# Starting an expert loop on full tiles during dispatch, and an unsplit fp32 shared expert

## The diff under test

The loop's table is now made in two parts. The first is made after the third group has been counted, and holds the first 48 full tiles; the second holds all other tiles. The loop waits for three groups to be dispatched, runs tiles 0 to 47, and waits for the last group and the padding rows ahead of tile 48. The padding is stored after the first twelve tile loads. The tile outputs have a ring of twelve rows of buffers instead of four. The shared expert and the router's logits take fp32 operands in one product each, and their splits are gone. The second expert weights are split in another order and partly earlier. The last stage gives each partition four neighbouring token rows of a group instead of rows 128 apart. Below is the core of the diff.

```diff
-        rows = allocator(over)("rows", [P, 2, G, ROW])
+        tokens = allocator(over)("tokens", [P, U, ROW])
         over.close()
-        tokens = sb("tokens", [P, U, ROW])
+        rows = [sb("rows_0", [P, G, ROW])]
+        sb("tokens_rest", [P, U - G, ROW])
+        rows.append(sb("rows_1", [P, G, ROW]))
         token_ids = tokens[:, :, :].bitcast(u32)
         pad_rows = sb("pad_rows", [P, ROW])
-        xTh2, xTl2 = sb("xTh", [P, 2, KC * GT], f32r), sb("xTl", [P, 2, KC * GT], f32r)
-        xTh, xTl = xTh2[:, 0, :], xTl2[:, 0, :]
+        over = ExitStack()
+        xTh, xTl = allocator(over)("xTh", [P, KC * 2 * P], f32r), allocator(over)("xTl", [P, KC * 2 * P], f32r)
+        over.close()
+        x2T = [sb("x2T_0", [P, KC * GT])]
+        over = ExitStack()
+        y_rings = [allocator(over)("y_over_x2T", [P, G, D])]
+        over.close()
+        x2T.append(sb("x2T_1", [P, KC * GT]))
         y = sb("y", [P, G, D])
+        y_rings += [sb("y_more", [P, G, D]), y]
...
-        def slot_tiles(eng, step, turn=None, drain=DRAIN):
+        def slot_tiles(eng, step, turn=None, drain=DRAIN, before_late=None):
 
 
             turn = turn or (lambda i: None)
@@ -233,13 +233,20 @@
             for k in range(U):
                 step(k, k, 0, regs)
             end = ST // U
-            with eng.Fori(1, end) as i:
-                regs = turn(i)
-                for k in range(U):
-                    step(i * U + k, k, i, regs)
+            for a, b in (((1, EARLY // U), (EARLY // U, end)) if before_late else ((1, end),)):
+                with eng.Fori(a, b) as i:
+                    regs = turn(i)
+                    for k in range(U):
+                        step(i * U + k, k, i, regs)
+                if b < end:
+                    before_late()
             regs = turn(end)
             for k in range(ST - end * U + drain):
                 step(end * U + k, k, end, regs)
+
+        def y_row(k):
+
+            return y_rings[k // G][:, k % G, :]
...
-            sp.wait_ge(pad_at_made, 1)
-            pad_regs = [sp.alloc_register(f"pad_at_{e}") for e in range(E)]
-            sp.load(pad_regs, pad_at[0:1, 0:E])
-            for e in range(E):
-                at = bass.RuntimeValue.of_register_unchecked(pad_regs[e], min_val=0, max_val=E * CAP)
-                sp.dma_start(slots[bass.ds(at, P), :], pad_rows[:, :]).then_inc(pads_stored, 16)
-            store_shared(3, 0)
-            store_shared(3, 1)
 
 
             sp.wait_ge(table_read, 1)
-            for k in range(2):
-                sp.wait_ge(dispatched[k], NDISP * NGRP // 2)
-            sp.wait_ge(pads_stored, 16 * (5 + E))
+            sp.wait_ge(dispatched[0], NDISP * 2)
+            sp.wait_ge(dispatched[1], NDISP)
 
             def step(j, k, i, at):
                 static = isinstance(j, int)
@@ -388,21 +379,38 @@
                     return
                 if not static or j >= U:
 
-                    sp.wait_ge(scattered[k % RY], (i * (U // RY) + k // RY - U // RY + 1) * 16)
+                    sp.wait_ge(scattered[k], i * 16)
                 sp.dma_start(tokens[:, k, :], slots[bass.ds(at[k], P), :]).then_inc(loaded[k], 16)
-
-            slot_tiles(sp, step, lambda i: turn_values(sp, i, 0, 1, E * CAP))
-
-            for k in range(RY):
-                sp.wait_ge(scattered[k], 16 * len(range(k, ST, RY)))
+                if static and j == U - 1:
+                    store_shared(3, 0)
+                    store_shared(3, 1)
+                    store_pads()
+
+            def store_pads():
+                sp.wait_ge(pad_at_made, 1)
+                pad_regs = [sp.alloc_register(f"pad_at_{e}") for e in range(E)]
+                sp.load(pad_regs, pad_at[0:1, 0:E])
+                for e in range(E):
+                    at = bass.RuntimeValue.of_register_unchecked(pad_regs[e], min_val=0, max_val=E * CAP)
+                    sp.dma_start(slots[bass.ds(at, P), :], pad_rows[:, :]).then_inc(pads_stored, 16)
+
+            def all_rows_placed():
+
+                sp.wait_ge(dispatched[1], NDISP * 2)
+                sp.wait_ge(pads_stored, 16 * (5 + E))
+
+            slot_tiles(sp, step, lambda i: turn_values(sp, i, 0, 1, E * CAP), before_late=all_rows_placed)
+
+            for k in range(U):
+                sp.wait_ge(scattered[k], 16 * len(range(k, ST, U)))
             for g in range(NGRP):
                 for a in range(3):
                     sp.dma_start(part[:, g, a, :, :],
-                                 sums[a][g * GT:(g + 1) * GT, :].rearrange("(t p) d -> p t d", p=P)
+                                 sums[a][g * GT:(g + 1) * GT, :].rearrange("(p t) d -> p t d", p=P)
                                  ).then_inc(parts_in[g], 16)
             for g in range(NGRP):
                 sp.wait_ge(summed, g + 1)
-                sp.dma_start(out[g * GT:(g + 1) * GT, :].rearrange("(t p) d -> p t d", p=P),
+                sp.dma_start(out[g * GT:(g + 1) * GT, :].rearrange("(p t) d -> p t d", p=P),
                              part[:, g, 0, :, :]).then_inc(out_stored, 16)
...
-                pe.wait_ge(xTl_made, 2 * g + 2)
-                for t in range(G):
-                    for n, (a, c) in enumerate((a[:, g % 2, :], c) for a in (xTh2, xTl2) for c in range(KC)):
-                        end = nc.tensor.matmul(logit_ps(g)[:, t, :, :], a[:, c * GT + t * P:c * GT + (t + 1) * P],
-                                               gate_parts_r[:, c, :, :], start=n == 0, stop=n == 2 * KC - 1)
+                for h in range(2):
+                    pe.wait_ge(x2T_made[h], g + 1)
+                    for t in (2 * h, 2 * h + 1):
+                        for c in range(KC):
+                            end = nc.tensor.matmul(logit_ps(g)[:, t, :],
+                                                   x2T[g % 2][:, c * GT + t * P:c * GT + (t + 1) * P],
+                                                   gate_w_in[:, c, :], start=c == 0, stop=c == KC - 1)
                 end.then_inc(logits_done, 1)
...
-                        end = split_product(dst[0:r, :], W1sh[:, k, a], W1sl[:, k, a], xTh2[:, g % 2, tok],
-                                            xTl2[:, g % 2, tok],
-                                            k == 0, k == KC - 1)
+                        end = nc.tensor.matmul(dst[0:r, :], W1s[:, k, a], x2T[g % 2][:, tok],
+                                               start=k == 0, stop=k == KC - 1)
...
-                    end = split_product(outs_ps[h][:, t, :], hsh[0:r, c1, tok], hsl[0:r, c1, tok],
-                                        W2sh[0:r, c1, :], W2sl[0:r, c1, :], c1 == 0, c1 == SC - 1)
+                    end = nc.tensor.matmul(outs_ps[h][:, t, :], hid_s[0:r, c1, tok], W2s[0:r, c1, :],
+                                           start=c1 == 0, stop=c1 == SC - 1)
...
+                if static and j == 0:
+                    pe.wait_ge(s_out_made, 2 * NGRP)
...
-            pe.wait_ge(s_out_made, 2 * NGRP)
...
-            for m in range(14, 17):
-                high(m)
-            shared_high(n, 0)
+            high(14)
+            high(15)
             shared_tanh(n, 1)
-            high(17)
-            high(18)
-            shared_high(n, 1)
+            high2(0)
             shared_tanh(n, 2)
-            shared_high(n, 2)
+            act.wait_ge(x2_stored, 16 * NGRP)
+            high2(1)
             act.wait_ge(table_turned, 1)
-            nc.scalar.copy(tile_table[:, :, :], table_ps[:, :, 0:SW]).then_inc(table_read, 1)
-            act.wait_ge(x2_stored, 16 * NGRP)
-            for q in range(2):
-                high2(q)
+            nc.scalar.copy(tile_table[:, :, 0:EARLY], table_ps[:, 0:2, 0:EARLY])
+            nc.scalar.copy(tile_table[:, :, EARLY:SW], table_ps[:, 2:4, 0:SW - EARLY]).then_inc(table_read, 1)
+            high2(2)
             shared_out(n, 0)
             shared_out(n, 1)
-            for q in range(2, E // Q2):
-                high2(q)
+            high2(3)
...
-                    k2 = (k - 2) % RY
                     act.wait_ge(c_down_done, j - 1)
-
-                    wait(act, scattered[k2], (i * (U // RY) + (k - 2) // RY) * 16)
-                    nc.scalar.copy(y[:, k2, :], y_ps[:, k % 2, 0:D]).then_inc(c_y_made, 1)
-
-            act.wait_ge(shared_stored[0], 16 * NGRP)
-            act.wait_ge(shared_stored[1], 16 * NGRP)
+                    if static and j - 2 == 2 * G:
+                        for h in range(2):
+                            act.wait_ge(shared_stored[h], 16 * NGRP)
+                    nc.scalar.copy(y_row((k - 2) % U), y_ps[:, k % 2, 0:D]).then_inc(c_y_made, 1)
...
+            def early_table():
+
+                tiles_over(full, 1, ALU.is_ge)
+                prefix_of(full)
                 nc.vector.tensor_scalar(passed, prefix[:, 0, 8:], const[:, C_ID1:C_ID1 + 1], None, ALU.is_lt)
-                chained(nc.vector.tensor_scalar(skip, tiles_of[:, :], -float(P), float(CAP), ALU.mult, ALU.add))
```

(170 more changed lines are left out.)

96 lines of the change are left out of this document (28 added, 68 removed).

## The program it belongs to

```python
def _L0_ffn_ref(x, gate_w, w1, w2, shared_w1, shared_w2):
    H, I, E, TOP_K = (256, 176, 16, 6)          # shared: IS = 352
    shared_out = _silu_and_mul(xf @ shared_w1.T) @ shared_w2.T
    logits = xf @ gate_w.T
    probs = softmax(logits)
    routing_weights, selected = top_k(probs, TOP_K)
    combine = zeros((T, E)).at[arange(T)[:, None], selected].add(routing_weights)
    gate_up = einsum('th,eoh->teo', xf, w1)
    act = _silu_and_mul(gate_up)
    moe_out = einsum('te,tei,ehi->th', combine, act, w2)
    return moe_out + shared_out
x = x + tanh(g_xattn[0]) * _L0_xattn_ref(_layernorm(x), ctx_2048, mask)
x = x + tanh(g_ffn[0]) * _L0_ffn_ref(_layernorm(x), ...)
```

## The kernel as it stood

| what | value |
|---|---|
| time, median of 3 runs | 466.56 us (465.1 to 467.38) |
| span of the profiled execution | 462.5 us |
| mean granted TensorE clock | 0.873 |
| TensorE busy | 349.8 us |
| VectorE busy | 318.2 us |
| ScalarE busy | 207.8 us |
| GpSimd busy | 276.9 us |
| GpSimd, indirect stores of rows to `slots` (96) | 105.6 us busy, 1.10 us each |
| GpSimd, indirect additions of tiles to the sums (111) | 1.54 us each |
| SyncE's wait for the last of the stores to `slots` | 22.6 us |

### Its profile

One profiled execution on the slowest core, in us unless ns is written; L12 is line 12 of the kernel. 1 busy time (PEld: TensorE's weight loads), 2 busy tenths in 40 slices (PEclk: granted clock), 3 DMA queues, 4 the chain that ended last, 5 costly groups with the idle time before them and its releaser, 6 DMA issues.

```text
span 462.5 us, 9343 instructions
## 1 busy us (share of the span) xinstructions
PE 349.8 (76%) x2239; PEld 322.3 (70%) x2240; DVE 318.2 (69%) x1010; ACT 207.8 (45%) x580; POOL 276.9 (60%) x211
## 2 busy tenths in 40 slices
PE   1869759789697600899989899898989899898100
PEld 1657658587584500798989899898989899897000
DVE  4875996887848740487868878787878778786044
ACT  1541426346314610365656556565656566565000
POOL 0000777777777885086767767676768767676300
PEclk9985968959857865799999999999999999999655
DMA  7589357954899822567887878687787878775698
GB/s 242 178 271 371 140 177 258 289 196 151 165 263 346 290 97 97 155 102 128 135 137 120 142 119 137 114 142 131 119 147 124 132 122 137 120 118 59 125 347 298
DMA packets 66202, 80.26 MB, mean 174 GB/s; under 512 B 6786, under 2 KB 60164, under 8 KB 66182
## 3 DMA queue, kind: packets, MB, share of 16 engines
q1 hardware_dynamic: 45590, 51.30, 37.1%
q0 software_dynamic: 20592, 28.72, 36.6%
HBM read 40.00 MB, written 39.99 MB: 173 GB/s over the span
## 4 chain that ended last, share of the span: by engine, by line
PE 56%; POOL 14%; issue 12%; DVE 8%; DMA 4%; SPq 3%; ACT 2%; POOLq 1%; DVEq 0%; ACTq 0%
POOL slots L1136 14%; PE bank L414 9%; PE bank L416 9%; PE bank L415 9%; PE bank L586 6%; PE bank L624 3%; PE bank L627 3%; PE bank L628 3%; PE bank L625 3%; PE bank L626 3%; SPq L400 3%; PE bank L611 3%; PE bank L612 3%; DMA part<-sum_z 2%; PE bank L470 2%
## 5 line engine op out<-in xcount | busy, mean ns | idle before, releaser
L1136 POOL DMA_INDIRECT slots<-rows,place_ids x96 | 105.6, 1100 | 75.7 <-issue 75.4
L414 PE MATMUL bank<-W1h,xTh 128*128 x222 | 82.0, 369 | 0.6 <-DVE xTl L1087 0.6
L1152 POOL DMA_INDIRECT sum_x<-y,tokens x37 | 57.1, 1542 | 32.9 <-DMA sum_y<-y,tokens 15.2
L1152 POOL DMA_INDIRECT sum_y<-y,tokens x37 | 57.0, 1542 | 29.9 <-ACT y L799 18.0
L586 PE MATMUL bank<-const,tokens 128*128 128x128 f32 x222 | 43.4, 278 | 38.1 <-DMA tokens<-slots 26.9
L416 PE MATMUL bank<-W1h,xTl 128*128 x222 | 72.2, 325 | 0.0
L415 PE MATMUL bank<-W1l,xTh 128*128 x222 | 71.9, 324 | 0.0
L1087 DVE TENSOR_TENSOR xTl<-bank,xTh 128x256 fp32r<-128x256 f32 x111 | 47.1, 425 | 34.2 <-ACT xTh L779 31.2
L1152 POOL DMA_INDIRECT sum_z<-y,tokens x37 | 57.0, 1541 | 17.1 <-DMA sum_x<-y,tokens 11.2
L788 ACT ACTIVATE gated<-bank 128x176 f32<-128x176 f32 x111 | 35.3, 318 | 61.9 <-PE bank L416 61.9
L779 ACT CAST xTh<-bank 128x256 fp32r<-128x256 f32 x111 | 41.9, 378 | 35.0 <-PE bank L586 34.8
(11 more groups left out here) (151 smaller groups left out, 840.4 us busy)
## 6 DMA issues: line engine op xcount, KB each, us to landing
tokens<-slots SPq DMA_DIRECT2D x111, 144.0 KB, 2.5
raw<-in_w SPq DMA_DIRECT2D x16, 352.0 KB, 5.4
slots<-pad_rows SPq DMA_DIRECT2D x17, 144.0 KB, 6.1
x_in<-in_x SPq DMA_DIRECT2D x4, 512.0 KB, 6.0
ctxT_in<-in_ctx_t SPq DMA_DIRECT2D x4, 512.0 KB, 5.0
ctx_in<-in_ctx_n SPq DMA_DIRECT2D x4, 512.0 KB, 4.1
sum_x<-x_in SPq DMA_DIRECT2D x4, 512.0 KB, 3.6
sum_z<-pad_rows SPq DMA_DIRECT2D x1, 2048.0 KB, 9.9
```

Source lines behind the costliest of these rows:

```text
L414: nc.tensor.matmul(dst, lh, rh, start=start, stop=False)
L1136: nc.gpsimd.indirect_dma_start(out=slots, out_offset=bass.IndirectOffsetOnAxis(ap=place_ids[:, g % 2, t, r:r + 1], axis=0), in_=rows[:, g ...
L1152: nc.gpsimd.indirect_dma_start(out=sums[k % 3], out_offset=bass.IndirectOffsetOnAxis(ap=token_ids[:, k, IDC:IDC + 1], axis=0), in_=y[:, k ...
```

## A guess before measuring

GpSimd's one-after-another indirect stores were taken to bound the kernel around the change. 466.6 less 18 (early start), 3 (earlier dispatch) and 4 (last stage) gave about 441 us, less 2 for the clock 439, range 427 to 453.

## Measured

Run time went down by 5.8%.

The changed kernel takes 438.96 us (median of 4 runs, 437.58 to 440.2) beside 465.83 us (median of 4 runs, 464.53 to 467.38) for the kernel before. The ratio is 0.942, 95% interval 0.938 to 0.947: 26.9 us less. The two profiled executions have spans of 436.7 and 462.5 us, 25.8 us apart.

What follows compares the result with a forecast made beforehand.

Steps and rivals of the forecast that it cites:

- the last dispatch, and not compute, bounds the stretch before the loop: Before the expert loop: GpSimd issues 96 indirect stores one after another, and the loop waits for the last.
- The gain of the early start: Expert loop: begins after three groups are dispatched, first tile some 16 to 24 us earlier, counted as 18 us.
- The range for the new start: Start of the expert loop: 160 to 168 us, when the work that ends last was put to finish.
- What bounds the start: Before the loop: the last group's shared expert and the split of the second weights end last, at 160 to 168 us.
- A stall of perhaps 3 us at the end of the ring of twelve output rows: Early loop: first outputs wait in twelve rows until GpSimd ends dispatch near 180 us; TensorE stalls perhaps 3 us.
- GpSimd works off its backlog: Loop after dispatch: a scatter costs GpSimd 1.54 us plus issue, under the tile's 2.1 us or so, so the backlog drains.
- The way to 470 us: Last group's routing 10 us later, GpSimd's scatters pace the loop at 2.3 us a tile; slower had chance 0.04.
- The cost of fp32 on TensorE: Shared expert and router: 512-column product 0.95 to 1.2 us, 4 to 6 us a group, last group's shown at loop start.
- The first dispatch 3 us earlier: Start of dispatch: VectorE and ScalarE lose their splits, so it may begin 3 us earlier, worth 2 to 3 us.
- The last stage: Tail of 27 us: pieces of 4 KB instead of 1 KB issue faster and save about 4 us.
- A warmer start of TensorE's clock: TensorE's clock: some warmer start, worth 2 us, taking the forecast from about 441 to 439 us.

Runs made afterwards that it cites:

- second reading: The changed kernel with its loop's first load also meant to wait for half of the last group's stores to be issued, though nothing was delayed: 437.65 us.

## Looking back

### Why the prediction was right

The main cause: the expert loop no longer waits for the last group's rows, and works through most of its first twelve tiles while GpSimd still dispatches that group. With that alone undone (the first load held until all groups were dispatched) the kernel took 461.24 us instead of 438.96, so 22.3 of the 26.9 us gained are its work.

The predicted time, 439 us, was met within 0.1 us. The mechanism was right; that closeness is luck: the terms (18 us for the early start, 3 for an earlier dispatch, 4 for the last stage, 2 for the clock) erred in both directions and cancelled.

- That the last dispatch, and not compute, bounds the stretch before the loop: right. GpSimd's last store begins at 178.9 us instead of 180.8, hardly earlier; what changed is that TensorE no longer waits for it.
- The gain of the early start, put at 18 us: mis-sized. The last tile's output is made 24.5 us earlier by the trace, and 22.3 us come back when the early start is undone. The range for the new start, 160 to 168 us, held at its edge (160.4; 161.4, 161.7 and 163.7 us in the three other traces in which nothing held the first load back). But the forecast took it from the old load of the first tile, at 184.3 us, and so had the loop 16 to 24 us earlier. The old first product started at 188.3 us: on the same footing it was 20 to 28 us, and came out as 27.9.
- What bounds the start, put down to the last shared expert and the split of the second weights: right for the second part. The shared expert was done by 155 us, and TensorE waited 5.05 us for VectorE, whose subtractions for the second weights stand ahead of the loop's first one in its program; 2.06 us of that VectorE itself waited for ScalarE's copy of those weights. But the start is not the tight limit: 5.4 us later cost 0.3 us (439.29 us), 14.8 us later cost 9.2 (448.16).
- A stall of perhaps 3 us at the end of the ring of twelve output rows: right in size and place, 3.5 us ahead of tile 12, but nine outputs were made by then. What was missing was a token buffer for tile 12, which the landing of the first scatter freed.
- GpSimd works off its backlog and TensorE sets the pace after that: right. Scatters are issued 1.85 us apart and tiles are turned 2.00 us apart, and after tile 12 TensorE waits for no load. With six tiles ahead instead of twelve the kernel took 453.4 us. When the start came 14.8 us later but the first scatter only 3.9, it lost 9.2. The way to 470 us, routing pushed 10 us later and a scatter chain of 2.3 us a tile, did not come: the last group's dispatch was not later at all.
- The cost of fp32 on TensorE, 0.95 to 1.2 us for 512 columns and showing in the start of the loop: too high, and its place was wrong. A product took 0.88 us at a granted clock of 1.00, against 0.70 for three passes; four times the 0.23 us of one pass would be 0.93, already below the range. TensorE finished the shared expert not later but earlier, at 155.0 us instead of 159.6 (155.0 to 158.2 in the seven traces with fp32 products). It waited for VectorE's hidden values for 2.8 us there instead of 5.3, and from 140 to 160 us its granted clock was 0.91 instead of 0.74; which of the two did how much was not run.
- The first dispatch 3 us earlier: half of it at most. It begins at 45.6 us instead of 47.2, and the last store 1.8 us earlier. But in the six other kernels with the same instructions up to there it begins between 45.6 and 47.2 us, beside one trace of the kernel before, so a gain is not shown.
- The last stage, put at 4 us less: mis-sized. With its rows 128 apart again the kernel took 441.16 us, 2.2 more, and the traces show 27.3 against 24.7 us. Issue became much cheaper (the later loads took 1.3 to 2.0 us each to issue, and now mostly 0.44), but 8.4 MB still have to move. They moved at 305 GB/s before and 336 after, and that sets the stretch.
- A warmer start of TensorE's clock, put at 2 us: not seen. In both kernels the products follow each other mostly 0.29 us apart for the first 3.23 us of the loop, and 0.16 us apart soon after, so the start at the lower level cost the same before and after.

The two parts that were undone one at a time give 22.3 and 2.2 us. The 2.4 us left (26.9 less both) would belong to the fp32 operands, the freed engines and the other order of the splits together, which no run took apart; that is hardly more than the 1.3 us between two readings of the changed kernel. The ring of twelve was not run by itself either: it is part of what lets the early start work.

### What to carry to other kernels

When a loop waits for the last of a slow producer, look for the inputs that are complete already (here the full tiles of three groups), and give the loop as many buffers, for inputs and for outputs, as it can fill in that time. The gain is then about the smaller of the buffers' worth of work and the time waited. Here these were twelve tiles at 2.0 us, 24 us, against 27.9 us; the last output came 24.5 us earlier, and 22.3 us came back with the early start undone: the buffers were tight, and a start 5.4 us later cost 0.3 us. Find which of the two is tight before moving the start further. A change of number format that adds passes on one engine need not make its stage end later, if it takes work off two other engines in the chain; here the shared expert ended 1.5 to 4.7 us earlier, though no run took that step alone.

### What the runs showed of the hardware

**A long stall of GpSimd beside VectorE's subtractions.** A store to the slots takes GpSimd 0.98 us, but one takes 7.89. VectorE's timeline of the kernel after has a run of subtractions with both inputs in SBUF at the same time:

```profile
148.40 7.89 POOL L1132 DMA_INDIRECT slots<-rows,place_ids  x1 [0.30 <-issue]
...
148.55 6.89 DVE L999 TENSOR_TENSOR W2l<-raw,W2h 112x1024 fp32r<-112x1024 f32 x6
```

The store ends at 156.29, 0.85 us after the last of six subtractions (155.44). It is the same in the kernel before (store 154.80 to 161.24, the last four subtractions 155.77 to 160.39) and in the kernel whose start waits for the fourteenth store:

```profile
151.22 7.88 POOL L1134 DMA_INDIRECT slots<-rows,place_ids  x1 [0.30 <-issue]
...
151.36 6.89 DVE L1001 TENSOR_TENSOR W2l<-raw,W2h 112x1024 fp32r<-112x1024 f32 x6
```

In all eight traces the long store, of 6.44 to 8.14 us, ends 0.84 or 0.85 us after the last subtraction of such a run, though in the seven kernels with six subtractions it starts anywhere from 0.4 us ahead of the first to 0.5 us behind it. The whole run is not always waited out: in the kernel before one store ended at 154.49, 0.85 us after one subtraction (152.76 to 153.64) while the next was already under way. No run took the subtractions away, so the cause is argued and not shown. The Trainium skill ("SBUF — State Buffer", Who interferes with whom) has it that a VectorE instruction with two SBUF inputs contends with a GpSimd instruction that reads SBUF, and calls the shared port pair an exclusive lock. The traces fit that, with one GpSimd instruction mostly kept out for a whole run of VectorE's. The same section reports a probe in which `tensor_tensor`, the kind of these subtractions, did not stall DMAs; if the subtractions are the cause here, these indirect stores behave otherwise.

**An increment on GpSimd is not ordered behind its stores.** An increment that stood in GpSimd's program after the twelfth store of the last group, which runs at 163.13 us, released a load issued at 150.31. The completion semaphore of a store did delay the load: to 161.82 us with the eighth store, which ended at 158.80 in GpSimd's timeline, and to 171.17 with the fourteenth, which ended at 168.22.

**The clock after a short stall.** TensorE's wait ahead of tile 12 differs from trace to trace, and so does its clock behind it. From 187 to 192 us, in the changed kernel (a wait of 3.52 us, to 186.76) and in its second reading (2.31 us, to 186.37):

```profile
187.00:192.00 5.00, 5.00 (x27) 4.82 (x26) 2.08 (x6) 2.01 (x6) 4.09 (x4) 0.66 0.86 151
...
187.00:192.00 5.00, 4.18 (x30) 3.83 (x30) 2.59 (x8) 2.32 (x8) 4.22 (x3) 1.00 0.91 159
```

The third number from the right is the granted clock: 0.66 and 1.00. Two more traces pair up the same way: after the wait of 3.38 us with six tiles ahead the clock was 0.66 (203 to 208 us), after one of 2.38 us with the last stage's rows 128 apart it was 1.00. In the two low cases the products ran 0.29 us apart, as at 1.2 GHz, for about 3 us.
